# Other slots for the top-two chain, the w experts and the final add in a macaron block with a selective scan

### Which function is being tuned?

```python
def ffn(x):                                   # E = 8 experts, K = 2
    logits = einsum('btd,ed->bte', x, gate_w)
    _, idx = top_k(logits + lb_bias, K)
    w = sigmoid(take_along_axis(logits, idx))
    w = w / (sum(w) + 1e-06)                  # we: w at its expert, else 0
    hidden = square(relu(einsum('nd,ehd->neh', x, w1)))
    moe = einsum('ned,ne->nd', einsum('neh,edh->ned', hidden, w2), we)
    return moe + square(relu(x @ cfc.T)) @ cproj.T
def mamba(x):                                 # 256 channels, 16 states
    xb, z = split(rmsnorm(x) @ in_proj_w.T)
    u = silu(conv4(xb) + conv_b)
    dt_low, B, C = split(u @ x_proj_w.T)
    dt = softplus(dt_low @ dt_proj_w.T + dt_proj_b)
    h[t] = exp(dt * A) * h[t-1] + dt * u * B  # per channel and state
    y = (h . C + u * D) * silu(z)
    return rmsnorm(y @ out_proj_w.T + x)
x = x + 0.5 * ffn(layernorm(x))
x = x + mamba(layernorm(x))
x = x + 0.5 * ffn(layernorm(x))
```

### What was edited?

The slot tables change: the top-two chain goes from slots 11 to 14 to slots 15 to 18, the convolution's taps from 16 to 19 to 15 to 17, the x experts from 3 to 11 to 1 to 10, the w experts from 19 to 28 to 22 to 30. The final transposition and add of w go from slot 31 to slot 1 of the next iteration. The weights of both sides lie beside each other in `sw`, so one set of four products transposes 16 rows, one copy reads them, and one store writes them to DRAM; the broadcasts of x follow pair by pair as the w experts release `wbc`. The loop is written out, and all counts are constants.

```diff
-UX, UG, UW = 20, 3, 15
+UX, UG, UW = 20, 2, 14
-        sw = sb("sw", [P, GR, E])
+        sw = sb("sw", [P, TT, 2 * E])
-        swT = {"w": dbl[0:E, :], "x": sb("swT_x", [E, L])[:]}
+        swT = sb("swT", [2 * E, L])
-        X_FIN = 12
-        X_E = (3, 4, 5, 6, 7, 8, 9, 10, 11)
-        X_D = (4, 6, 6, 8, 8, 9, 10, 11, 12)
-        Y_LN, Y_NORM, Y_XM, Y_T = 12, 13, 14, 15
-        Y_TAP = ((16, 16, 17, 17), (18, 19, 19, 19))
-        Y_SIG, Y_U, Y_XP = (17, 19), (19, 20), 21
-        Y_DT, Y_LG, Y_SP, Y_MIN, Y_SPLIT = (21, 23), (22, 24), (23, 24), (24, 27), (25, 28)
-        Y_B, Y_C, Y_Z, Y_ZS, Y_SZ = 25, 26, (27, 28), (28, 30), (29, 31)
+        X_FIN, X_STACK = 11, 2
+        X_E = (1, 2, 4, 5, 6, 7, 8, 9, 10)
+        X_D = (2, 4, 5, 6, 7, 8, 9, 10, 11)
+        Y_LN, Y_NORM, Y_XM, Y_T = 11, 12, 13, 14
+        Y_TAP = ((15, 15, 15, 15), (16, 16, 17, 17))
+        Y_SIG, Y_U, Y_XP = (17, 18), (18, 19), 20
+        Y_DT, Y_LG, Y_SP, Y_MIN, Y_SPLIT = (20, 22), (21, 23), (22, 23), (23, 26), (24, 27)
+        Y_B, Y_C, Y_Z, Y_ZS, Y_SZ = 24, 25, (26, 27), (27, 29), (28, 30)
-        W_ST, W_NORM, W_T, W_SWT, W_FIN = 8, 8, 9, 14, 31
-        W_E = (19, 20, 22, 23, 24, 25, 26, 27, 28)
-        W_D = (20, 22, 23, 24, 25, 26, 27, 28, 30)
-        G_LN, G_NORM, G_T, G_GATE, G_BIAS, G_SWT = 4, 5, 7, 8, 8, 29
-        GATE, TOP, TOP_SQRT, TOP_END = 10, 11, 13, 14
+        W_ST, W_NORM, W_T, W_SWT, W_FIN = 8, 8, 9, 19, 1
+        W_E = (22, 23, 24, 25, 26, 27, 28, 29, 30)
+        W_D = (23, 24, 25, 26, 27, 28, 29, 30, 31)
+        G_LN, G_NORM, G_T, G_GATE, G_BIAS = 4, 5, 7, 8, 8
+        GATE, TOP, TOP_SQRT, TOP_END = 10, 15, 17, 18
...
-            iteration(0, 0, ("x", "g"))
-            with fori(0, 2) as pair:
-                iteration(pair * 2 + 1, 1, ("w", "x", "g"))
-                iteration(pair * 2 + 2, 0, ("w", "x", "g"))
-            iteration(5, 1, ("w", "x", "g"))
-            iteration(6, 0, ("w", "x"))
-            iteration(7, 1, ("w",))
-            side(8, 0, ("w",))
+            for n in range(NB):
+                iteration(n, n % 2, ("w",) * (n >= 1) + ("x",) * (n < NB - 1) + ("g",) * (n < NB - 2))
+            side(NB, 0, ("w",))
+        def finished(k, n):
+            if k == W_FIN and n >= 2:
+                return n - 2
+            if k == NT - 1 and n == NB:
+                return n - 1
+            return None
...
+            def store_weights(n, parts):
+                first_row = 0 if "w" in parts else E
+                last_row = 2 * E if "g" in parts else E
+                sp.wait_ge(swT_ok, n + 3)
+                sp.dma_start(w_dram[first_row:last_row], swT[0:last_row - first_row, :]).then_inc(w_stored, 16)
+                sp.wait_ge(w_stored, n * 16 + 48)
...
             def side(n, p, parts):
+                if n >= 2:
+                    store_out(n - 2)
+                if "w" in parts or "g" in parts:
+                    store_weights(n, parts)
                 if "w" in parts:
-                    spread_weights("w", n - 1)
+                    for i in range(E // 2):
+                        broadcast_weights("w", i)
...
-                if "x" in parts:
-                    stack(0, n + 1)
-                if "g" in parts:
-                    spread_weights("x", n + 2)
+                for i in range(E // 2):
+                    if i == X_STACK and "x" in parts:
+                        stack(0, n + 1)
+                    if "g" in parts:
+                        if "w" in parts:
+                            sp.wait_ge(t_ok["w"], (n - 1) * E + 2 * i + 2)
+                        broadcast_weights("x", i)
...
-                last = pe.matmul(bank["w"][0:E, a * P:(a + 1) * P], sw[:, {"w": 0, "x": TT}[c] + a, :], ident[:],
+                        last = pe.matmul(bank["w"][0:2 * E, a * P:(a + 1) * P], sw[:, a, :], ident[:], start=True, stop=True)
...
-                if "w" in parts and k == W_FIN:
-                    pe.wait_ge(oT_ok["w"], mw + 1)
-                    read = (swT_ok["x"], mg + 1) if "g" in parts else (relu_ok["w"], mw + 1)
-                    untranspose("w", read, oT)
+                q = finished(k, n)
+                if q is not None:
+                    pe.wait_ge(oT_ok["w"], q + 1)
+                    untranspose("w", (relu_ok["w"], q + 1), oT)
```

More of the change, by code:

```diff
@@ L112, in build_program @@
         inx_f = tS[0][:, 0:DI]
-        w_dram = {c: nc.dram_tensor(f"w_dram_{c}", [E, L], F32, kind="Internal").ap() for c in C}
+        w_dram = nc.dram_tensor("w_dram", [2 * E, L], F32, kind="Internal").ap()
         ln = [sb(f"ln{p}", [P, TT, DM]) for p in range(2)]
@@ L172, in build_program @@
         wn_ok = sem("wn")
-        swT_ok = {c: sem(f"swT_{c}") for c in C}
-        w_stored = {c: sem(f"w_stored_{c}") for c in C}
+        rows_ok = sem("rows")
+        swT_ok = sem("swT")
+        w_stored = sem("w_stored")
         w_bcast = {c: [sem(f"w_bcast_{c}{i}") for i in range(E // 2)] for c in C}
@@ L194, in later @@
         def later(count):
-            return not isinstance(count, int) or count > 0
+            return count > 0
         def more(n):
-            return not isinstance(n, int) or n < NB - 1
+            return n < NB - 1
         def use_w(m, u):
@@ L210, in use_x @@
             return m * UX + u
-        U_OUT, U_OT, U_T, U_GATE, U_SWT, U_MM, U_FIN = 0, 1, 2, 3, 4, 5, 14
-        UG_T, UG_GATE, UG_SWT = 0, 1, 2
+        U_OUT, U_OT, U_T, U_GATE, U_MM, U_FIN = 0, 1, 2, 3, 4, 13
+        UG_T, UG_GATE = 0, 1
         UX_MM, UX_FIN, UY_T, UY_X, UY_DTL, UY_DT, UY_B, UY_C, UY_Z = 0, 9, 10, 11, 13, 14, 16, 17, 18
-        X_FIN = 12
-        X_E = (3, 4, 5, 6, 7, 8, 9, 10, 11)
-        X_D = (4, 6, 6, 8, 8, 9, 10, 11, 12)
-        Y_LN, Y_NORM, Y_XM, Y_T = 12, 13, 14, 15
-        Y_TAP = ((16, 16, 17, 17), (18, 19, 19, 19))
-        Y_SIG, Y_U, Y_XP = (17, 19), (19, 20), 21
-        Y_DT, Y_LG, Y_SP, Y_MIN, Y_SPLIT = (21, 23), (22, 24), (23, 24), (24, 27), (25, 28)
-        Y_B, Y_C, Y_Z, Y_ZS, Y_SZ = 25, 26, (27, 28), (28, 30), (29, 31)
-        W_Y1, W_OUT, W_OT, W_R, W_MS, W_X2 = 2, 3, 4, 5, 5, 6
-        W_ST, W_NORM, W_T, W_SWT, W_FIN = 8, 8, 9, 14, 31
-        W_E = (19, 20, 22, 23, 24, 25, 26, 27, 28)
-        W_D = (20, 22, 23, 24, 25, 26, 27, 28, 30)
-        G_LN, G_NORM, G_T, G_GATE, G_BIAS, G_SWT = 4, 5, 7, 8, 8, 29
-        GATE, TOP, TOP_SQRT, TOP_END = 10, 11, 13, 14
+        X_FIN, X_STACK = 11, 2
[6 more added lines that the diff above has]
+        Y_B, Y_C, Y_Z, Y_ZS, Y_SZ = 24, 25, (26, 27), (27, 29), (28, 30)
+        W_Y1, W_OUT, W_OT, W_R, W_MS, W_X2 = 2, 3, 4, 5, 5, 6
+        W_ST, W_NORM, W_T, W_SWT, W_FIN = 8, 8, 9, 19, 1
[3 more added lines that the diff above has]
+        GATE, TOP, TOP_SQRT, TOP_END = 10, 15, 17, 18
         Y0_SLOT, SUM_LAG = 19, 5
@@ L250, in groups, with schedule @@
             return slice(0 if "w" in parts else TT, GR if "g" in parts else TT)
-        def schedule(iteration, side, fori, constants):
+        def schedule(iteration, side, constants):
             side(-2, 0, ("g",))
@@ L300, in _, with broadcast_weights, store_out @@
             load(sum_sel[:].rearrange("p r c -> p (r c)"), t["sum_sel"])
[L302 to L310, removed]
+            def store_weights(n, parts):
[4 more added lines that the diff above has]
+                sp.wait_ge(w_stored, n * 16 + 48)
+            def broadcast_weights(c, i):
+                pair = slice(2 * i, 2 * i + 2)
+                rows = slice(2 * i + (E if c == "x" else 0), 2 * i + 2 + (E if c == "x" else 0))
+                sp.dma_start(wbc[:, pair, :], w_dram[rows].unsqueeze(0).broadcast_to([P, 2, L])).then_inc(w_bcast[c][i], 16)
+            def store_out(m):
+                sp.wait_ge(out_ok, m + 1)
+                sp.dma_start(out[m].rearrange("(a p) d -> p a d", p=P), x2[:]).then_inc(stored, 16)
             def stack(h, m):
@@ L321, in side @@
             def side(n, p, parts):
+                if n >= 2:
+                    store_out(n - 2)
+                if "w" in parts or "g" in parts:
+                    store_weights(n, parts)
                 if "w" in parts:
-                    spread_weights("w", n - 1)
-                if not isinstance(n, int) or -2 < n < NB - 3:
+                    for i in range(E // 2):
+                        broadcast_weights("w", i)
+                if -2 < n < NB - 3:
                     sp.wait_ge(x1_ok, n + 2)
                     load_x(n + 3, 1 - p)
-                if "x" in parts:
-                    stack(0, n + 1)
-                if "g" in parts:
-                    spread_weights("x", n + 2)
+                for i in range(E // 2):
[5 more added lines that the diff above has]
+                        broadcast_weights("x", i)
                 if "x" in parts:
                     stack(1, n + 1)
[L333 to L337, removed]
+                if n == NB:
+                    store_out(n - 1)
+            schedule(side, side, lambda: load_x(1, 1))
```

(72 more changed lines are left out.)

### What did one profiled run look like?

The page is one execution under the profiler, slowest core; times in us unless marked ns, Lnnn a source line. Parts: engine busy times, 40 slices in busy tenths (PEclk is TensorE's granted clock), DMA queues, the critical chain, the costliest instruction groups (busy, mean ns, idle before and its releaser), DMA issues. The chain is left out here.

```text
span 997.1 us, 9653 instructions
## 1 busy us (share of the span) xinstructions
PE 748.7 (75%) x2336; PEld 320.1 (32%) x2336; DVE 785.8 (79%) x1394; ACT 511.0 (51%) x961; POOL 485.7 (49%) x380
## 2 busy tenths in 40 slices
PE   1565786688698969968698859885997689758827
PEld 1221232234233423323333423332433333223312
DVE  0441787789989997979899997999799988998632
ACT  1226543755287536835386537753684358524312
POOL 0002643783359435944368435943496347745400
PEclk9987596769799979989899979998998989767858
DMA  4200600060204102240206011320214020302001
GB/s 133 96 12 0 169 1 11 0 170 0 77 21 138 43 1 96 51 131 0 96 0 179 1 55 41 117 64 1 85 43 137 0 86 19 76 0 86 12 27 68
DMA packets 32964, 58.39 MB, mean 59 GB/s; under 512 B 6064, under 2 KB 15504, under 8 KB 32912
## 3 DMA queue, kind: packets, MB, share of 16 engines
q1 hardware_dynamic: 31760, 56.15, 19.0%
q10 hardware_dynamic: 1152, 1.70, 0.5%
HBM read 38.70 MB, written 2.36 MB: 41 GB/s over the span
## 5 line engine op out<-in xcount | busy, mean ns | idle before, releaser
L1012 POOL TENSOR_TENSOR pS<-hS,Crep 128x512 f32<-128x512 f32 x256 | 333.9, 1309 | 347.4 <-DVE hS L763 346.6
L763 DVE TENSOR_TENSOR_SCAN hS<-pA,bS 128x512 f32<-128x512 f32 x256 | 309.6, 1210 | 21.4 <-ACT pA L563 20.8
L395 PE MATMUL pA<-stk,rep_sel 128*128 128x512 f32 x256 | 163.5, 640 | 120.3 <-DVE hS L763 120.2
L563 ACT ACTIVATE pA<-pA,a_neg 128x512 f32<-128x512 f32 x256 | 165.9, 651 | 88.7 <-PE pA L395 87.5
L755 DVE TENSOR_TENSOR bS<-pU,Brep 128x512 f32<-128x512 f32 x256 | 172.7, 675 | 25.9 <-PE pU L404 22.1
L599 ACT ACTIVATE hid<-tS 128x512 f32<-128x512 f32 x144 | 90.6, 629 | 138.4 <-DVE tS L872 131.3
L376 PE MATMUL pAcc<-hid,w2T 128*128 128x512 f32 x288 | 146.2, 599 | 1.0 <-ACT hid L599 1.0
L395 PEld LDWEIGHTS pA<-stk,rep_sel 128*128 128x128 f32 x256 | 54.3, 212 | 245.6 <-DVE hS L763 208.2
L404 PE MATMUL pU<-stk,rep_sel 128*128 128x512 f32 x256 | 115.1, 450 | 3.6 <-DMA stk<-lo 3.6
L372 PE MATMUL bank_x<-xnT_x,w1T 128*128 128x512 f32 x144 | 82.5, 656 | 7.4 <-DVE tS L872 6.6
L412 PE MATMUL pY<-pS,sum_sel 128*32 128x512 f32 x512 | 80.6, 706 | 3.5 <-POOL pS L1012 3.5
(11 more groups left out here) (149 smaller groups left out, 958.1 us busy)
## 6 DMA issues: line engine op xcount, KB each, us to landing
wbc<-w_dram_x SPq DMA_DIRECT2D x32, 512.0 KB, 5.5
wbc<-w_dram_w SPq DMA_DIRECT2D x32, 512.0 KB, 5.4
stk<-hi SPq DMA_DIRECT2D x64, 128.0 KB, 2.4
stk<-lo SPq DMA_DIRECT2D x64, 128.0 KB, 2.4
x_in<-in_x SPq DMA_DIRECT2D x8, 256.0 KB, 6.5
out<-x SPq DMA_DIRECT2D x8, 256.0 KB, 3.5
hS<-in_rep_sel ACTq DMA_DIRECT2D x2, 256.0 KB, 7.0
w1T<-in_w1T ACTq DMA_DIRECT2D x2, 256.0 KB, 8.4
```

The lines of the kernel that those rows point to most:

```text
L395: pe.matmul(pA[k % 2][:], rep_sel[:, s, :], stk[0][h][:, q, :], start=True, stop=True).then_inc(dtrep_ok, 1)
L563: act.activation(pA[k % 2][:], pA[k % 2][:], ACT.Exp, scale=a_neg[:, k:k + 1]).then_inc(dA_ok, 1)
L763: dve.tensor_tensor_scan(hS[k % 4][:], pA[k % 2][:], bS[k % 4][:], 0.0, ALU.mult, ALU.add).then_inc(h_ok, 1)
L1012: pool.tensor_tensor(pS[k % 8][:], hS[k % 4][:], Crep[p][:], ALU.mult).then_inc(p_ok, 1)
```

### How fast was the old version?

| | |
|---|---|
| median of 3 runs | 1003.67 us (1000.5 to 1006.36) |
| span of the profiled execution | 997.1 us |
| VectorE (DVE) busy | 785.8 us, 79% |
| TensorE (PE) busy | 748.7 us, 75% |
| ScalarE (ACT) busy | 511.0 us, 51% |
| GpSimd (POOL) busy | 485.7 us, 49% |
| scan on VectorE, 256 times | 309.6 us, 1210 ns each |
| product with B on VectorE, 256 times | 172.7 us, 675 ns each |

### What did the forecast say?

VectorE was taken to set the pace, busy 97.16 of 107.00 us in steady iterations. Net about 3 us saved in each of seven iterations, plus 6 for the loop, made 27 us off 1003.67: 977 us, range 953 to 1004.

### Did it help?

The edit cost 1.6% of the run time.

The changed kernel takes 1017.66 us (median of 4 runs, 1015.82 to 1019.57) against 1002.09 us of the kernel before (median of 4 runs, a fourth added to the three above): slower, ratio 1.0156, 95% interval 1.0122 to 1.0189. The profiled execution spans 1017.8 us.

What follows compares the result with a forecast made beforehand.

Steps and rivals of the forecast that it cites:

- the idle time at the convolution taken as won: Convolution and w experts: laying the top-two chain over them should take about 5 of 6.3 us of VectorE waits an iteration.
- x1 laid bare: Slots 11 to 14: without the chain covering the hops from last x expert to x1, about 1 us of new waits.
- The loop: Loop entry, back edge and exit: unrolling removes these three edges, each about 2.7 us of pU wait, about 6 us once.
- The broadcast of the experts' weights (`wbc`) nearly covered: Three slots after the weights' rows: a chain of about 8.4 us against roughly 10 us of VectorE work, so nearly covered.
- Nine experts in ten slots: Expert slots: this density keeps TensorE nearly as full as VectorE, costing perhaps 1 us an iteration.
- The strongest way to the other side: Dense expert slots become TensorE-bound; u, x1 and broadcast each waited for about 2 us; iteration grows 2 us, near 1012 us.

### Why was the prediction wrong?

The forecast was 977 us, faster; the kernel takes 1017.66 us and is slower by 1.6% (1.2 to 1.9%).

- **Main cause.** The new slots thin out TensorE's work ahead of the state projection (the product that makes dt, B and C from u): the w experts that filled slots 19 and 20 now begin in slot 22. TensorE is busy 0.73 of 3 us there, and the granted clock falls to 0.50 (1.2 GHz). In the iteration looked at, the projection takes 3.70 instead of 1.95 us and the dt product behind it 2.07 instead of 1.12 us; in all seven iterations the projection takes 3.2 to 3.7 us. TensorE's order puts both ahead of the replications of dt and dt*u, so VectorE, which sets the pace, waits 2.3 to 4.3 us an iteration, 21.2 us in all. With three extra products in that idle time, whose result nobody reads, the projection took 1.94 us, the waits fell to 1.1 us each, 7.4 us in all, and the kernel took 1006.17 us. That is 11.5 of the 22.7 us that the change costs apart from its loop. The Trainium skill ("TensorE: Matmul & The Clock Gate", Part 1) says that throttled is the default state and that activity releases it; the trace agrees, with 0.50 at the projection after the nearly idle stretch and 1.00 after the unread products.
- **The step that failed: the idle time at the convolution taken as won, about 5 us of 6.3 us an iteration.** The forecast laid the top-two chain, VectorE's own work, over the convolution and the w experts behind it, and counted most of the waits there as won. The two at the convolution did go, 1.5 and 2.1 us. But a late iteration has VectorE idle 13.64 us where it had 9.35 us, and takes 110.20 instead of 106.30 us; 3 us less had been forecast. The sum counted what VectorE would no longer wait for, and left out that TensorE itself becomes idle, and slow, where the experts had been. No term of it stood for that.
- **x1 laid bare: a term of about 1 us an iteration, measured 2.2 us.** The mechanism was right, the size was not: without the chain to do, VectorE waits for the products that end in x1, the sum behind the first feed-forward part. Its waits for x1 are 20.1 us over the whole run, against 2.4 us in the kernel before. With the whole chain back in slots 11 to 14 they went in all seven iterations, the convolution's returned, and the kernel took 1011.51 us. With only the first third of the chain in slot 11, and TensorE kept busy ahead of the convolution and the projection, it took 1000.56 us; with the products alone 1008.04 us, and with only those ahead of the projection 1006.17 us. So 5.6 to 7.5 us hang on x1, less than its waits, and 1.1 us of wait for the gate stand in their place.
- **A term that the sum did not have: VectorE's own work.** Where the chain stands decides what runs beside GpSimd's products. With the whole chain back VectorE was busy 769.2 us instead of 789.5 us, but waited 46.9 us instead of 22.5 us for the replications of dt*u. The gain of 6.1 us is the small difference of such effects. Against the kernel before the sum hardly moved (785.8 and 789.5 us), so this term does not explain the loss by itself.
- **The loop: about 6 us, measured 7.2 us.** The old kernel with its loop written out took 994.95 us against 1002.12 us of the kernel before on the same chip. This step held, and it hides how much the rest costs: 1017.66 − 994.95 = 22.7 us lost, where 21 us won were forecast for it.
- **The broadcast of the experts' weights (`wbc`) nearly covered: held.** The steady iteration shows no wait for it; in the tail the transposition, the store and the broadcast take 1.89, 1.45 and 4.34 us, against 1.89, 1.46 and 4.15 us before.
- **Nine experts in ten slots: about 1 us more, roughly right.** Ten slots hold for the x experts; the w experts have nine, 22 to 30. VectorE's waits at the experts of both are 1.6 us for the bank of w, 0.7 us for that of x and 1.7 us that the profile puts down to issue, 4.0 us together, against 0.6, 0 and 2.0 us, 2.6 us together.
- **The strongest way to the other side** named waits for u, x1 and the broadcast in dense slots, 1012 us. The time came out 6 us beyond it, but not by that way: half of the 22.7 us come from the thin slots 18 to 21, not the dense ones, and of the three waits only x1's had about the size named (u 0.7 us, the broadcast none).

That TensorE's order alone is the trouble was tried: with the dt product one slot later VectorE's wait for the replication fell to 1.2 us, returned as 4.5 us for the w experts, and the kernel took 1021.07 us. What makes up the last 6 us or so between 1000.56 us and the 994.95 us of the old slots stays open.

### What carries over to other kernels?

Before moving an engine's work out of a stretch, ask what the stretch looks like afterwards to that engine too: here TensorE, left with short products between waits, fell to half its clock, and the next product on the path took 3.2 to 3.7 instead of 1.95 us. Price each gap by the wait that the pacing engine would meet next, since a wait removed at one place here came back at the next. In these runs a low clock cost time where the pacing engine waited for TensorE and none where it had other work: look for the stretch in which both hold. Compare the pacing engine's busy time as well as its waits: with the top-two chain put back VectorE had 20.3 us less work here, and the kernel gained only 6.1 us.

### What did the runs show of the hardware?

In the changed kernel the clock fell at a place where no single gap of TensorE was longer than 1.92 us (gaps of 1.11, 1.92 and 1.17 us between 717 and 724 us), with little work between them. Keeping TensorE busy there did not end the falls. With three unread products an iteration the clock fell some 16 us after the projection, at the w experts, in four of seven iterations, where it cost 2.0 to 2.2 us of wait; the changed kernel without them waits 2.1 us there in three. With seven more unread products ahead of the convolution it fell ahead of the projection in five of seven: in one of them it was 0.50 from 495 to 498 us, after TensorE had been busy 0.60 of 3 us, and two unread products took 3.61 instead of 1.98 us.

The first four taps of the convolution took 4.60 us with three unread products and 3.58 us with ten; both iterations took 109.1 us, as VectorE had its own work to do meanwhile. The kernel before has a low stretch too, 0.50 from 691 to 699 us, in which VectorE is busy 7.93 of 8 us. So the mean granted clock tells nothing of the loss: it is 0.875 in the profiled execution before and 0.867 in the one after.

A VectorE instruction can take longer because of where it now stands. The layer norm's subtraction and scaling before the Mamba part took 1.10 us for its four tiles in the kernel before, starting as GpSimd's product ended at 478.22 + 1.27 us; in the changed kernel it takes 2.05 us, while GpSimd's product runs (timelines, VectorE and GpSimd, before and after):

```profile
479.46 1.10 DVE L785 TENSOR_SCALAR ln<-x,mean_y,rstd_y 128x128 f32<-128x128 f32 x4
478.22 1.27 POOL L1012 TENSOR_TENSOR pS<-hS,Crep 128x512 f32<-128x512 f32 x1 [4.93 <-DVE hS L763]
```

```profile
695.62 2.05 DVE L799 TENSOR_SCALAR ln<-x,mean_y,rstd_y 128x128 f32<-128x128 f32 x4
695.78 1.29 POOL L1030 TENSOR_TENSOR pS<-hS,Crep 128x512 f32<-128x512 f32 x1 [5.08 <-DVE hS L777]
```

It is so in all seven iterations of both kernels, and with the chain put back in slots 11 to 14, where the product no longer runs beside it, the same line takes 1.10 us again. The Trainium skill ("GPSIMD Engine Reference", Specifications) says that GpSimd shares its SBUF interfaces with VectorE, with contention for VectorE instructions in a two-port mode or with two SBUF inputs. The rows agree with the sharing; which of the two cases this is, no run here shows. Other instructions got shorter in turn, so that VectorE's sum hardly moved (785.8 and 789.5 us).
